# Winograd convolution with group norm: the row differences of images 1 to 15 on GpSimd instead of VectorE

**Profiler page.** How to read it: one execution, slowest core, us unless ns; L and a number is a source line. 1 busy time by engine, 2 the same in 40 slices (tenths; PEclk the granted TensorE clock), 3 DMA queues, 4 the chain that set the end, 5 groups by cost and what they waited for, 6 DMA issues and landing times.

```text
span 854.9 us, 11861 instructions
## 1 busy us (share of the span) xinstructions
PE 783.0 (92%) x4755; PEld 468.5 (55%) x4755; DVE 765.2 (90%) x878; ACT 556.5 (65%) x650; POOL 58.2 (7%) x78
## 2 busy tenths in 40 slices
PE   3053999999999999999999999999999999999992
PEld 1022565656565655656565655656565655655551
DVE  4996999999999999999999999999999999998330
ACT  5677777767766667668776667667776667443221
POOL 1000000000000000000000000000000000000000
PEclk9997999999999999999999999999999999999998
DMA  8023467777786767777787766777877767555656
GB/s 336 0 88 130 116 181 203 211 209 221 189 225 193 204 171 196 209 205 220 189 226 203 207 166 193 207 204 217 224 190 210 207 172 195 123 130 136 150 141 160
DMA packets 23671, 157.27 MB, mean 184 GB/s; under 512 B 2752, under 2 KB 2752, under 8 KB 19520
## 3 DMA queue, kind: packets, MB, share of 16 engines
q0 software_dynamic: 9216, 51.38, 33.8%
q1 hardware_dynamic: 14400, 105.13, 32.1%
HBM read 105.12 MB, written 51.38 MB: 183 GB/s over the span
## 4 chain that ended last, share of the span: by engine, by line
PE 89%; DVE 7%; issue 1%; DMA 1%; ACT 1%; POOLq 0%; POOL 0%; SPq 0%; DVEq 0%; ACTq 0%
PE PS L764 87%; PE PS L736 1%; DMA Z<-w 1%; DVE Z L590 1%; DVE Y L471 1%; DVE GB L540 1%; DVE GB L549 0%; DVE U L582 0%; DVE filt L468 0%; DVE U L572 0%; DVE U L575 0%; DVE U L586 0%; DVE U L462 0%; DVE U L569 0%; ACT unread L312 0%
## 5 line engine op out<-in xcount | busy, mean ns | idle before, releaser
L764 PE MATMUL PS<-Z,filt 128*128 128x392 f16 (+1 forms) x4608 | 766.7, 328 | 27.1 <-DVE Z L590 15.4
L764 PEld LDWEIGHTS PS<-Z,filt 128*128 128x128 f16 x4608 | 450.3, 98 | 335.5 <-issue 19.7
L590 DVE SCALAR_TENSOR_TENSOR Z<-U,scale,Z 128x3136 f16<-128x3136 f32 (+1 forms) x66 | 168.9, 2586 | 1.7 <-ACT Z L348 1.7
L379 ACT ACTIVATE Y<-PS,bias,alpha 128x784 f32<-128x784 f32 x64 | 64.3, 1004 | 152.9 <-PE PS L764 152.9
L348 ACT ACTIVATE Z<-U,scale 128x3136 f16<-128x3136 f32 (+1 forms) x66 | 141.2, 2185 | 12.2 <-DVE U L586 6.1
L367 ACT ACTIVATE M<-PS 128x784 f32<-128x784 f32 x64 | 52.1, 814 | 96.7 <-PE PS L764 96.7
L265 POOL DMA_DIRECT2D Y<-x x64 | 55.4, 866 | 784.4 <-ACT Y L379 772.8
L312 ACT ACTIVATE unread<-X,neg_mean 128x1568 f32<-128x1568 f32 x64 | 102.2, 1597 | 3.3 <-ACT unread L312 0.4
L295 ACT ACTIVATE X<-X 128x3136 f32<-128x3136 f32 x32 | 89.8, 2808 | 0.0
L616 DVE TENSOR_TENSOR PS_sum<-M,PS 128x784 f32<-128x784 f32 x64 | 61.7, 964 | 23.3 <-PE PS L764 23.3
L374 ACT ACTIVATE Y<-Y,bias,alpha 128x784 f32<-128x784 f32 x64 | 66.1, 1032 | 0.6 <-DVE Y L624 0.6
(11 more groups left out here) (83 smaller groups left out, 264.6 us busy)
## 6 DMA issues: line engine op xcount, KB each, us to landing
X<-x SPq DMA_DIRECT2D x32, 1568.0 KB, 7.6
Y<-x POOLq DMA_DIRECT2D x64, 784.0 KB, 7.1
out<-Y SPq DMA_DIRECT2D x64, 784.0 KB, 3.5
Z<-w SPq DMA_DIRECT2D x3, 768.0 KB, 5.8
bias<-b SPq DMA_DIRECT2D x1, 1.0 KB, 16.2
```

The costliest lines, as they stand in the source:

```text
L379: act.activation(Y[:, k % YSLOTS, 0:TILE:TILE - 1], PS[:, B_Y0:B_Y3 + 1, 0:NPOS], ACT.Relu, bias=bias[:, c:c + 1], scale=alpha[:, :]).then ...
L590: dve.scalar_tensor_tensor(z_rows(slot, 1, h, places), U[:, from_places], scale[:, u // 2 % 2, h:h + 1], z_rows(slot, 0, h, places), ALU.m ...
L764: ins = pe.matmul(PS[:, bank, at:at + e - a], filt[:, i, kw, half, c * P:(c + 1) * P], Z[:, slot, part, half, PLACE[i], a:e], start=fresh ...
```

**Old kernel.**

| what | value |
|---|---|
| median of 3 | 857.9 us (857.76 to 858.66) |
| profiled execution | 856.67 us, span 854.9 us |
| TensorE matmul busy | 783.0 us (92%) |
| VectorE busy | 765.2 us (90%) |
| ScalarE busy | 556.5 us (65%) |
| GpSimd busy | 58.2 us (7%) |
| chain that ended last | TensorE 89%, VectorE 7% |

**Reference program.**

```python
# x: (16, 56, 56, 256) f32, W: (3, 3, 256, 256), b: (256,)
def _ternary(w): t = 0.7 * mean(abs(w)); return sign(sign(w + t) + sign(w - t))
w_q = alpha(W) * _ternary(W)                 # alpha: mean size of the weights kept
v = group_norm(x, G=32, eps=1e-5)            # over rows, columns and 8 channels
y = conv_general_dilated(v, w_q, (1, 1), 'SAME', NHWC, HWIO)
out = x + relu(y + b)
```

**Patch.** Units 0 and 1 (the first image) stay as they are. From unit 2 on, GpSimd makes FC. It waits for the load, for ScalarE's channel sum, which rewrites X in place, and for the U rows of the unit before. Its DMA starts are interleaved: the row differences of unit u, then the additions of blocks 2u-6 and 2u-5. VectorE keeps its wait on `fc_made` ahead of the first product.

```diff
-            for k in range(BLOCKS):
+
+            def row_differences(u):
+                slot = u % XSLOTS
+                pool.wait_ge(x_loaded[slot], 16 * (u // XSLOTS + 1))
+                pool.wait_ge(summed, u + 1)
+                pool.wait_ge(u_in_made, inner_turn(u - 1))
+                if u == HALVES:
+                    pool.wait_ge(u_out_made, HALVES)
+                pool.tensor_tensor(FC[:, :, :, :], X[:, slot, :, 2:4], X[:, slot, :, 0:2], ALU.subtract
+                                   ).then_inc(fc_made, 1)
+
+            def add_input(k):
                 c, image, j = place_of(k)
                 slot = k % YSLOTS
                 pool.wait_ge(relu_made, k + 1)
                 pool.dma_start(Y[:, slot].rearrange("p r e -> p (r e)"), x[c, :, image, j],
                                accum_op=ALU.add).then_inc(added[slot], 16)
+
+            for u in range(2, UNITS):
+                row_differences(u)
+                for k in (2 * u - 6, 2 * u - 5):
+                    if k >= 0:
+                        add_input(k)
+            for k in range(2 * UNITS - 6, BLOCKS):
+                add_input(k)
...
                     dve.wait_ge(u_in_made, inner_turn(u - 1))
                     tile_differences(u)
-                    row_differences(u, FC[:, :, :, :])
```

**Forecast.** The prediction took TensorE to bound the kernel where the change acts, with VectorE close behind. Contention over SBUF would make VectorE short by 0.3 to 0.7 us per unit: 857.9 + 15 = 873 us, range 857 to 894.

**Effect.** New time over old: 1.010, so slower.

The changed kernel takes 866.73 us (865.89 to 867.27) against 857.91 us: +8.8 us, a ratio of 1.010 with an interval of 1.0083 to 1.0118; both are medians of four executions. The profiled execution took 867.17 us with a span of 865.4 us.

The account below looks back on a forecast made before the run.

Parts of the forecast that it names:

- TensorE is the bound, so that relieving VectorE brings nothing.: From 160 to 400 us TensorE is busy for all 240 us; taking L535, 1.79 us, from VectorE in 30 units brings nothing.
- VectorE has 2.48 us to spare per unit without the subtraction.: In ten units from 160 to 400 us VectorE waits 0.69 us each; without L535, 2.48 us spare per 24.0 us unit.
- GpSimd's instruction takes about 3.7 us.: The moved subtraction: 0.398 us for 128 elements a partition, scaled to 1568 is 4.9 us, less a fixed part: 3.7 us.
- Its latency is hidden.: In unit 3 tile differences start at 87.02 us, FC's first reader at 99.20 us, so the subtraction's latency alone is hidden.
- The cost is contention over SBUF, of which a part is hidden under the steps with an input from PSUM.: GpSimd's subtraction contends with VectorE over SBUF; part may fall on L616 and L617, 1.93 us together, one input from PSUM.
- 0.3 to 0.7 us per unit remain, 15 us in all.: Likeliest case: with partial overlap 0.3 to 0.7 us per unit remain, 9 to 21 us; 15 us added to 857.9.
- The second hiding place of the prediction, VectorE's waits: Part of the subtraction's span might fall on VectorE's waits, 0.69 us per unit, as well as on L616 and L617.
- The prediction's figure for a full hold, 36 us: If VectorE stands still for all 3.7 us, it is short by 1.2 us per unit, 36 us over 30 units.

**Why the prediction was right, and which term was too large.**

The main cause: VectorE stands still while GpSimd's subtraction reads SBUF, as soon as VectorE comes to an instruction with two SBUF inputs. Per unit (half the channels of one image) this takes 2.86 us from VectorE: its first output row, `Y<-PS_sum`, has a mean of 1.992 us over two blocks per unit, 0.56 us before. The subtraction moved away gives it 1.79 us. VectorE had 0.69 us idle per unit, so that it became the bound: 24.29 us per unit in place of TensorE's 23.97. Over the 27 units that VectorE paces, from 89 to 750 us, this makes 8.7 of the 8.8 us measured.

- **TensorE is the bound, so that relieving VectorE brings nothing.** Right. With the differences made by neither engine the kernel took 857.02 us, a ratio of 0.9998 (0.9989 to 1.0007).
- **VectorE has 2.48 us to spare per unit without the subtraction.** Right as a size: the hold of 2.86 us exceeds it by 0.38 us, and the unit grew by 0.32 us, as VectorE's other instructions were slightly shorter (0.956 us for `QD`, 0.963 before).
- **GpSimd's instruction takes about 3.7 us.** Too long for the use made of it. Its row has a mean of 3.88 us, but the row is not the hold: where the subtraction was moved onto VectorE instructions with two SBUF inputs, the hold was 3.31 us. The 3.7 was 4.9 us, scaled up from an instruction of another kind with 128 elements, less a fixed part that nothing had measured; that it came within 0.4 us is in part luck. The Trainium skill, GPSIMD Engine Reference, section 3.1, "Elementwise — side-by-side cycle accounting", gives 4497 ns for a tensor_tensor addition of 2048 f32 elements on GpSimd, against 2293 ns on VectorE. Scaled to 1568 elements that is an estimate of 3.44 us; the one row of the changed kernel with nothing before it in GpSimd's queue, 3.52 us, agrees.
- **Its latency is hidden.** Right. In the changed kernel VectorE never waits for it. With the subtraction in two halves, of which the second started only some 3.6 us ahead of its first reader (404.43 and 408.06 us), the time was 856.95 us.
- **The cost is contention over SBUF, of which a part is hidden under the steps with an input from PSUM.** Right in mechanism. These steps, `PS_sum` and `QD`, are the sum and the difference that VectorE makes of a block's products, with one operand in PSUM. `QD` ran under the subtraction in 0.95 us; the next instruction, both inputs in SBUF, took 3.74 us. With the subtraction halved and laid under those steps the kernel took 856.95 us; laid on the low parts of Z, which have two SBUF inputs, 878.11 us. A fill of the same tile by GpSimd, 4.67 us per unit of writes without reads, cost nothing: 857.54 us. The Trainium skill, SBUF — State Buffer, section "Who interferes with whom", says that a VectorE instruction with at most one SBUF input, outside the two-port modes, does not contend with GpSimd, and that one with two contends with a GpSimd instruction that reads SBUF but not with one that only writes it; all three clauses agree with these runs.
- **0.3 to 0.7 us per unit remain, 15 us in all.** This is the mis-sized term. 0.32 us remained, at the low end, and for 27 units and not 30: 8.7 us, not 15. The middle of the span, 0.5 us, stands for a hold of 3.7 us of which 0.7 us is hidden. Measured were 3.31 us, of which 0.45 us is hidden; the two errors partly cancel, by luck, to a hold of 2.86 us in place of 3.0. The other part is VectorE's own work, 21.43 us per unit and not 24.0 - 2.48 = 21.52. How much is hidden depends on where the subtraction starts, which the kernel before could not show. In the changed kernel it starts behind the DMA issue that follows ScalarE's relu, at the start of `QD` in one unit and near its end in the next, so that some 0.7 and 0.1 us are hidden in turn. The second hiding place of the prediction, VectorE's waits, was not there: they are already part of the 2.48 us to spare, and VectorE was busy for 240.00 of 240 us.

The prediction's figure for a full hold, 36 us, was also too high: the kernel whose subtraction falls wholly on instructions with two SBUF inputs lost 20.6 us against the kernel before on the same chip (878.11 - 857.47). Its hold was 3.31 us and not 3.7, VectorE's own work 21.40 us, and its units 24.71 us apart in place of 23.97.

**What to carry to other kernels.**

Before moving an elementwise instruction from VectorE to GpSimd, write down which engine paces the stretch and how much VectorE has idle, then charge VectorE for the time that GpSimd reads SBUF beside instructions with two SBUF inputs; here 2.86 us were lost for 1.79 us gained. If the work must go to GpSimd, cut it to the length of VectorE's instructions that take an operand from PSUM and start it with them; here that removed the loss and gained nothing (856.95 us against 857.47), as TensorE was the bound. In a profile, look for a VectorE instruction that is several times its usual length and ends just behind a GpSimd instruction.

**What the runs showed of the hardware that was not expected.**

- The hold does not go by the size of the instruction held: one of two elements per partition took 3.49 us in place of 0.15 us, one of 1568 elements 5.1 us in place of 1.84. Nor does it need a common tile: this one reads neither the input nor the output of the subtraction.
- It goes both ways. Started 0.17 us after a VectorE instruction of 3.46 us with two SBUF inputs, the subtraction's row became 6.68 us long; it then got its turn although VectorE had its next instruction ready.
- A GpSimd row began 0.3 us before the DMA issue ahead of it ended (424.13 and 424.43 us). The row (mean 3.88 us) overstates the time in which the engine holds VectorE (3.31 us).
